# A layered graph kernel: engine orders rewritten, extra matmuls in the opening, one subtraction moved to GpSimd, batch 3's row sums split

### What does this kernel compute?

```python
h = jnp.maximum(_layernorm(x, axis=-1), 0.0)               # x: 32 x 256 x 1024, rows of 1024
x = x + _L0_gnn_ref(h, adj, L0_gnn_b1, adj, L0_gnn_b2)     # adj (256 x 256) serves as both weights
# in _L0_gnn_ref, per batch:
fv = x.mean(axis=1); nf = fv / jnp.linalg.norm(fv, axis=1, keepdims=True)
sim = nf[:, :, None] * nf[:, None, :]
_, idx = jax.lax.top_k(sim, kk + 1)                        # 8 neighbours, the first is dropped
adj = jnp.zeros((Bn, Nn, Nn), x.dtype).at[b_ix, r_ix, idx].set(1.0)
adj = jnp.maximum(adj, jnp.swapaxes(adj, 1, 2))            # symmetric, diagonal set to 1
h = jax.nn.relu(_gc(xr, adj, W1, b1))                      # _gc: einsum(adj / deg, x @ W.T + b)
h = _gc(h, adj, W2, b2)
```

### What was edited?

TensorE's opening gets 46 and 14 more unused matmuls, around the sums of batch 0, and its wait for batch 0's first normalized half; the sums of batches 0 and 3 are issued in two parts (`h_hi` rows, then `h_lo` rows), and batch 3's parts stand around the first-layer product of batch 1, half 0. The subtraction that makes `h_lo[0, 0]` goes from VectorE to GpSimd. The orders of ScalarE, VectorE and GpSimd are changed in the opening and in every pair. The number of useful operations stays.

```diff
@@ -488,30 +488,30 @@
                 high_h(s, 3, 0)
                 relu_half(s, 0, 0)
                 high_h(s, 3, 1)
+                count_positive(s, 0)
                 small_r8(s, 0)
                 relu_half(s, 0, 1)
-                count_positive(s, 0)
+                relu_tops(s, 0)
                 high_r(s, 0, 0)
-                relu_tops(s, 0)
                 copy_sums(s, 2)
+                high_r(s, 0, 1)
+                norm_h(s, 4, 0)
+                relu_half(s, 1, 0)
                 relu_tops(s, 1)
-                high_r(s, 0, 1)
-                relu_half(s, 1, 0)
-                norm_h(s, 4, 0)
                 high_r(s, 1, 0)
                 relu_half(s, 1, 1)
+                high_h(s, 4, 0)
                 norm_h(s, 4, 1)
+                high_h(s, 4, 1)
                 fix_cols(s, 0)
                 fix_cols(s, 1)
-                high_h(s, 4, 0)
-                high_h(s, 4, 1)
                 high_r(s, 1, 1)
 
             def opening():
                 one, two = Step(-2), Step(0)
                 norm_h(one, 2, 0)
+                norm_h(one, 2, 1)
                 high_h(one, 2, 0)
-                norm_h(one, 2, 1)
                 norm_h(one, 3, 0)
                 high_h(one, 3, 0)
                 norm_h(one, 3, 1)
@@ -523,28 +523,28 @@
                 high_h(two, 2, 0)
                 norm_h(two, 2, 1)
                 high_h(two, 2, 1)
+                norm_h(two, 3, 0)
                 count_positive(two, 0)
-                norm_h(two, 3, 0)
+                norm_h(two, 3, 1)
                 high_h(two, 3, 0)
-                norm_h(two, 3, 1)
                 high_h(two, 3, 1)
+                relu_half(two, 0, 0)
                 act.wait_ge(consts_done, 5)
                 small_r8(two, 0)
-                relu_half(two, 0, 0)
+                relu_half(two, 0, 1)
+                high_r(two, 0, 0)
+                high_r(two, 0, 1)
+                copy_sums(two, 2)
                 relu_tops(two, 0)
-                high_r(two, 0, 0)
-                copy_sums(two, 2)
-                relu_half(two, 0, 1)
                 relu_tops(two, 1)
-                high_r(two, 0, 1)
                 relu_half(two, 1, 0)
+                relu_half(two, 1, 1)
                 high_r(two, 1, 0)
-                relu_half(two, 1, 1)
                 norm_h(two, 4, 0)
-                high_r(two, 1, 1)
                 norm_h(two, 4, 1)
                 high_h(two, 4, 0)
                 high_h(two, 4, 1)
+                high_r(two, 1, 1)
                 fix_cols(two, 0)
                 fix_cols(two, 1)
 
@@ -579,6 +579,12 @@
                 pool.wait_ge(q["first_eps"], b + 1)
                 nc.gpsimd.tensor_tensor(rstd[:, g, e:e + 1], var_eps[:, e:e + 1], minus_half[:, e:e + 1], ALU.pow
                                         ).then_inc(q["first_pow"], 1)
+
+            def first_low(b, c):
+
+                pool.wait_ge(q["h_hi_ready"], C * b + c + 1)
+                nc.gpsimd.tensor_tensor(h_lo[:, b, c], h_f[:, b, c], h_hi[:, b, c].bitcast(F32), ALU.subtract
+                                        ).then_inc(q["h_lo_pool"], 1)
 
             def power(s, off):
 
@@ -633,8 +639,8 @@
             def pair(s):
                 low_h(s, 2, 0)
                 low_h(s, 3, 1)
+                keep_flag(s, 0)
                 fix_tops(s, -2)
-                keep_flag(s, 0)
                 power(s, 4)
                 fix_tops(s, -1)
                 gather(s, 2)
@@ -643,9 +649,10 @@
                 one, two = Step(-2), Step(0)
                 first_power(0)
                 first_power(1)
-                first_power(2)
+                first_low(0, 0)
                 pool.wait_ge(w_ready, 1)
                 nc.gpsimd.tensor_tensor(w_lo[:], w_t[:], w_hi[:].bitcast(F32), ALU.subtract).then_inc(w_ready, 1)
+                first_power(2)
                 first_power(3)
                 pool.wait_ge(q["h_lo_pool"], 2)
                 low_h(two, 2, 0)
@@ -906,6 +913,8 @@
             def first_low(b, c):
 
                 dve.wait_ge(q["h_hi_ready"], C * b + c + 1)
+                if c == b % 2:
+                    dve.wait_ge(q["h_lo_pool"], b)
                 nc.vector.tensor_tensor(h_lo[:, b, c], h_f[:, b, c], h_hi[:, b, c].bitcast(F32), ALU.subtract
                                         ).then_inc(q["h_lo_pool" if c == b % 2 else "h_lo_vec"], 1)
 
@@ -920,18 +929,17 @@
                 bn(zero, 5, 1)
                 bn_end(zero, 5)
                 first_variance(1)
-                first_low(0, 0)
+                first_shift(1)
                 first_high(0, 1)
-                first_shift(1)
                 bn(one, 4, 0)
+                bn(one, 4, 1)
                 bias_parts()
+                bn_end(one, 4)
                 first_low(0, 1)
-                bn(one, 4, 1)
                 first_low(1, 0)
-                bn_end(one, 4)
                 first_low(1, 1)
+                bn(one, 5, 0)
                 first_variance(2)
-                bn(one, 5, 0)
                 bn(one, 5, 1)
                 first_shift(2)
                 top_first(one, 2)
@@ -952,34 +960,34 @@
                 small_vectors(two, 0)
                 bn(two, 5, 0)
                 bn(two, 5, 1)
+                bn_end(two, 5)
+                variance(two, 4)
                 bn(two, 6, 0)
-                bn_end(two, 5)
                 low_r(two, 0, 0)
+                low_r(two, 0, 1)
                 top_first(two, 2)
-                variance(two, 4)
+                fix(two, 0)
                 top_drop(two, 2)
                 top_rest(two, 2)
-                low_r(two, 0, 1)
+                shift(two, 4)
                 top_next(two, 2)
-                shift(two, 4)
                 top_find(two, 2)
+                fix(two, 1)
                 top_clamp(two, 2)
                 low_r(two, 1, 0)
-                fix(two, 0)
-                fix(two, 1)
                 out_half(two, 0, 0)
 
             def pair(s):
+                low_h(s, 2, 1)
                 bn(s, 4, 1)
                 sum_top(s, 0)
                 out_half(s, -2, 1)
                 bn_end(s, 4)
+                copy_delta(s, 0)
+                small_vectors(s, 0)
                 low_r(s, -1, 1)
-                small_vectors(s, 0)
-                low_h(s, 2, 1)
+                sum_low(s, 2)
                 low_h(s, 3, 0)
-                sum_low(s, 2)
-                copy_delta(s, 0)
                 bn(s, 5, 0)
                 bn(s, 5, 1)
                 sum_low(s, 3)
@@ -990,10 +998,10 @@
                 variance(s, 4)
                 top_drop(s, 2)
                 out_half(s, -1, 1)
+                shift(s, 4)
                 top_rest(s, 2)
-                shift(s, 4)
+                top_next(s, 2)
                 least_flag(s)
-                top_next(s, 2)
                 fix(s, 0)
                 top_find(s, 2)
                 low_r(s, 0, 1)
@@ -1001,8 +1009,8 @@
                 low_r(s, 1, 0)
                 fix(s, 1)
                 out_first(s)
+                last_delta(s)
                 bn(s, 6, 0)
-                last_delta(s)
 
             def closing(s):
                 low_r(s, -1, 1)
@@ -1105,18 +1113,20 @@
                                                 start=(c == 0), stop=(c == C - 1))
                 last.then_inc(q["top_ready"], 1)
 
-            def sums(s, off):
+            def sums(s, off, parts=(0, 1)):
 
                 if not s.has(off, B):
                     return
                 e, sl = (s.k + off) % 2, (s.k + off) % HS
-                if e == 0 and s.has(off - 2, B):
+                if e == 0 and s.has(off - 2, B) and 0 in parts:
                     pe.wait_ge(q["fv_copied"], s.pair(off - 2, plus=1))
                 pe.wait_ge(q["h_hi_ready"], s.val(C, off, C))
                 summed = s.has(off - HS, B)
                 rows = [h_hi[:, sl, c] for c in range(C)]
                 rows += [lo_sum[e][:]] if summed else [h_lo[:, sl, c] for c in range(C)]
                 for n, y in enumerate(rows):
+                    if n // C not in parts:
+                        continue
                     if n == C and summed:
                         pe.wait_ge(q["lo_summed"], s.val(1, off, -LOOP0 - 1))
                     elif n == C:
@@ -1126,7 +1136,7 @@
                         last = nc.tensor.matmul(ps_fv[0:ROWS, nh * HALF:(nh + 1) * HALF], pick_row[:, e, :],
                                                 y[:, nh * HALF:(nh + 1) * HALF],
                                                 start=(e == 0 and n == 0), stop=(e == 1 and n == len(rows) - 1))
-                if e == 1:
+                if e == 1 and 1 in parts:
                     last.then_inc(q["fv_ready"], 1)
 
             def keep_busy(count):
@@ -1138,7 +1148,11 @@
                 one, two = Step(-2), Step(0)
                 pe.wait_ge(consts_done, 1)
                 keep_busy(90)
-                sums(one, 2)
```

(8 more changed lines are left out.)

### What does the profiler show before the change?

The page is one execution under the profiler, slowest core; times in us unless marked ns, Lnnn a source line. Parts: engine busy times, 40 slices in busy tenths (PEclk is TensorE's granted clock), DMA queues, the critical chain, the costliest instruction groups (busy, mean ns, idle before and its releaser), DMA issues.

```text
span 442.0 us, 7913 instructions
## 1 busy us (share of the span) xinstructions
PE 427.5 (97%) x2022; PEld 342.2 (77%) x2022; DVE 407.8 (92%) x690; ACT 351.7 (80%) x689; POOL 192.2 (43%) x582
## 2 busy tenths in 40 slices
PE   6798999999999999999999999999999999999996
PEld 6386778688787878878787887878788787878884
DVE  6989999999999999999999999999999999878454
ACT  3699978879798897979799797969979796994550
POOL 1243453625545452544554353464445346443112
PEclk9599999999999999999999999999999999999999
DMA  8910025264372627245270725427162632212225
GB/s 318 411 62 2 1 92 195 96 212 170 122 260 95 199 88 285 95 172 208 95 270 28 271 95 205 175 96 283 42 246 92 234 147 96 96 76 116 96 95 195
DMA packets 18346, 67.75 MB, mean 153 GB/s; under 512 B 1424, under 2 KB 1808, under 8 KB 18320
## 3 DMA queue, kind: packets, MB, share of 16 engines
q1 hardware_dynamic: 18320, 67.44, 41.5%
HBM read 33.88 MB, written 33.55 MB: 153 GB/s over the span
## 4 chain that ended last, share of the span: by engine, by line
PE 80%; DVE 9%; DMA 4%; issue 4%; ACT 2%; POOL 0%; DVEq 0%; POOLq 0%; SPq 0%; ACTq 0%
PE ps_main L1032 68%; PE ps_fv L1126 9%; DVE stats L721 3%; PE ps_top L1103 3%; DMA x_sb<-x_in 2%; DMA out<-x_sb 1%; DVE h_lo L809 1%; ACT h_f L413 1%; DVE lo_sum L828 1%; ACT h_hi L423 1%; PE ps_main L1043 1%; PE ps_fv L1032 1%; DVE found L698 1%; DVE sim_rest L687 1%; DVE top L693 1%
## 5 line engine op out<-in xcount | busy, mean ns | idle before, releaser
L472 ACT ACTIVATE r_f<-ps_main,relu_bias 128x1024 f32<-128x1024 f32 x64 | 71.3, 1114 | 51.3 <-PE ps_main L1032 46.1
L573 POOL TENSOR_TENSOR h_lo<-h_f,h_hi 128x1024 fp32r<-128x1024 f32 x30 | 76.6, 2553 | 63.4 <-ACT h_hi L423 63.2
L797 DVE SCALAR_TENSOR_TENSOR x_sb<-ps_main,bias,x_sb 128x1024 f32<-128x1024 f32 x62 | 78.9, 1274 | 7.5 <-PE ps_main L1032 6.1
L413 ACT ACTIVATE h_f<-x_sb,neg_mr,rstd 128x1024 f32<-128x1024 f32 x64 | 78.9, 1235 | 8.2 <-DVE neg_mr L740 8.2
L817 DVE SCALAR_TENSOR_TENSOR r_lo<-r_f,r,r_hi 128x1024 fp32r<-128x1024 f32 x64 | 81.9, 1279 | 0.5 <-ACT r_hi L482 0.3
L721 DVE BATCH_NORM_STATS2 stats<-x_sb 128x6 f32<-128x512 f32 x128 | 79.0, 676 | 2.8 <-DMA x_sb<-x_in 2.8
L1032 PE MATMUL ps_main<-h_hi,w_lo 128*128 128x512 f32 x256 | 80.4, 395 | 0.7 <-DVE x_sb L797 0.7
L1032 PE MATMUL ps_main<-h_hi,w_hi 128*128 128x512 f32 x256 | 79.2, 391 | 0.0
L600 POOL TENSOR_TENSOR cols<-h_hi,h_lo 128x2 f32 x256 | 41.3, 203 | 83.2 <-issue 48.5
L1032 PE MATMUL ps_main<-r_hi,w_lo 128*128 128x512 f32 x248 | 76.9, 391 | 0.0
L1032 PE MATMUL ps_main<-r_hi,w_hi 128*128 128x512 f32 x248 | 76.5, 390 | 0.0
(11 more groups left out here) (79 smaller groups left out, 492.6 us busy)
## 6 DMA issues: line engine op xcount, KB each, us to landing
x_sb<-x_in SPq DMA_DIRECT2D x30, 1024.0 KB, 5.1
out<-x_sb SPq DMA_DIRECT2D x30, 1024.0 KB, 4.3
x_sb<-x_in SPq DMA_DIRECT2D x4, 512.0 KB, 4.8
out<-x_sb SPq DMA_DIRECT2D x3, 512.0 KB, 2.7
out<-x_sb SPq DMA_DIRECT2D x2, 256.0 KB, 3.1
w_t<-w_t_in SPq DMA_DIRECT2D x1, 256.0 KB, 8.2
ident<-ident_in SPq DMA_DIRECT2D x1, 64.0 KB, 16.9
bias<-b_in SPq DMA_DIRECT2D x2, 1.0 KB, 7.8
```

What stands on the lines that cost most here:

```text
L413: nc.scalar.activation(h_f[:, bb % HS, c], x_sb[:, bb % XS, c], ACT.Relu, bias=neg_mr[:, g, e, c:c + 1], scale=rstd[:, g, e, c:c + 1], acc ...
L472: nc.scalar.activation(r_f[:, e, m], ps_main[:, m * N:(m + 1) * N], ACT.Relu, bias=relu_bias[:, g, m, e:e + 1], scale=1.0 / DEG ** 2, accu ...
L573: nc.gpsimd.tensor_tensor(h_lo[:, bb % HS, c], h_f[:, bb % HS, c], h_hi[:, bb % HS, c].bitcast(F32), ALU.subtract).then_inc(q["h_lo_pool"], 1)
L797: nc.vector.scalar_tensor_tensor(out=part, in0=half, scalar=bias2[:, m:m + 1], in1=part, op0=ALU.add, op1=ALU.add).then_inc(q["out_done"], 1)
```

### How fast was the old version?

| item | before |
|---|---|
| time, median of 3 runs | 443.42 us (443.27 to 443.97) |
| the profiled execution: time, span | 443.83 us, 442.0 us |
| mean granted TensorE clock | 0.988 of full speed |
| TensorE (PE) busy | 427.5 us, 97% |
| VectorE (DVE) busy | 407.8 us, 92% |
| ScalarE (ACT) busy | 351.7 us, 80% |
| GpSimd (POOL) busy | 192.2 us, 43% |
| chain that ended last | PE 80%, DVE 9%, DMA 4%, issue 4%, ACT 2% |

### What was expected?

From about 50 us TensorE was taken as the bound. Outcomes ran from a 1.3 us gain (0.6 kept, the 0.7 us wait gone) to a small loss, likeliest about 0.4 us gained: 443.0 us, range 441.6 to 444.7.

### Faster or slower?

Change in run time: +2.9%.

The changed kernel took 460.12 us (454.47 to 465.09, 4 runs) beside 443.70 us (443.27 to 444.46, 4 runs) for the kernel before. The ratio is 1.029, with a 95% interval of 1.020 to 1.038; it leaves out the two executions that lie more than 1.5% above the fastest (461.33 us, which is the profiled one, and 465.09 us). So the kernel became 3 to 4% slower, and its time, steady within 0.3% before, now spreads over 10 us. The span of the profiled execution is 459.5 us.

The account below looks back on a forecast made before the run.

Parts of the forecast that it names:

- In the pairs it can only keep that state or spoil it: Pairs, between 100 and 200 us: TensorE is busy all 100 us at full clock, so the change cannot gain there.
- The strongest way to the other side: Pairs: VectorE's new order brings 0.1 us waits in each of 15 pairs, stalling TensorE by 1.5 us, for 444.9 us.
- less slack: Each pair: VectorE's subtraction now stands ahead of the second output half, leaving that half less slack; no separate size given.
- Opening, sums 0.9 us sooner: Opening: extra matmuls keep full clock, so batches 0 and 1's sums end about 0.9 us sooner; 0.45 us counted.
- 0.6 us sooner: Opening: the second-layer products were expected to start about 0.6 us sooner than before.
- Batch 3's sums around the product: Opening: splitting batch 3's sums lets TensorE do a first-layer product where it waited 1.4 us for GpSimd's remainder.
- The 0.7 us wait for the output ahead of TensorE's product at 49.88 us: End of opening: VectorE's output write at 48.56 us ends this wait; write expected at 48.6 to 48.8, wait perhaps gone.

### Why was the prediction wrong?

The forecast was 443.0 us, within 441.6 to 444.7; measured were 460.12 us. The main cause is that VectorE's and GpSimd's full-size subtractions of `h_lo` came to overlap in the pairs, and that the one that starts second stands still until the first has ended. With all the new orders kept and only GpSimd's subtractions of the pairs cut to 64 of 1024 columns, the kernel took 449.04 us: of the 16.4 us lost against the kernel before, 11.3 came back. That share is rough, as the executions of the changed kernel range from 454.47 to 465.09 us, but even the fastest of them is 5.4 us slower. In that test 1.2 us of loss were left in the pairs, and 4.2 us in the opening.

With VectorE's pair order of before in the otherwise changed kernel, no subtraction of VectorE in the pairs was held either, and the kernel took 453.96 us. There every pair was longer by some 0.5 us for another reason: the products and VectorE's subtractions waited for ScalarE.

- **"In the pairs it can only keep that state or spoil it": right, but the spoiling was sized too small.** The strongest way to the other side was to be a wait of 0.1 us in each of 15 pairs, 444.9 us. It came as 2.1 to 2.3 us more on a single VectorE instruction, the subtraction now at the head of the pair, in 4 of 14 pairs of the profiled execution. With the sum of the top columns behind it, TensorE waited 1.7 to 2.3 us each time, and after two of the four waits the granted clock showed 0.61 and 0.57 for some 4 us. These four pairs cost 11.4 us, and the others 1.8 us together: 13.2 us where the prediction had nothing, or 1.5 us at the worst.
- **The step that failed: the moved subtraction was left at its duration from the trace of before.** The prediction gave the moved subtraction no new price, which leaves it at the 1.2 us that it had taken, and spoke of its new place only as "less slack" for the output half. In the trace of before, VectorE's subtractions in the pairs never waited for GpSimd, and that was a property of the order. VectorE's two ran from 80.89 to 83.23 us, its sum of `h_lo` from 83.16 to 84.37, and GpSimd's subtraction began at 83.31. It took 3.33 us where it takes 2.40 alone, so the hold was there to be read, on the engine that had the slack for it.
- **How close it is.** Starting 0.15 us after GpSimd, VectorE's subtraction took 3.33 us; starting 0.02 us ahead of it, 1.20 us. This is the likely reason why the executions now differ by 10 us, though only one of them was profiled: without such meetings in the pairs they differed by 1.6 us (the short GpSimd subtractions), and with one in every pair by 0.3 us (the kernel of 506.49 us, below). The one subtraction moved to the head of the pair in the kernel before gave 479.83 us; moved back from there in the changed kernel, behind the `r_lo` of the batch before, it gave 506.49 us, since the next subtraction then met GpSimd's in every pair. So no single moved line is "the" bad one: each order has its own meetings.
- **Opening, sums 0.9 us sooner: wrong in its size and sign, right in its means.** The clock stayed at 1.00 from 10 to 20 us, where it had been 0.67 and 0.50, and the first four sum matmuls took 1.13 us instead of 1.97. But the subtraction given to GpSimd started at 12.88 us and VectorE's rounding of `h_hi` at 12.91; the rounding took 2.88 us instead of 0.69 and ended at 15.79. The sums began at 15.84 instead of 13.26. Second-layer products began at 47.22 instead of 43.57, where 0.6 us sooner was forecast. Of about 4 us, the runs lay 0.7 to 1.4 us on this meeting: with that subtraction alone moved to GpSimd in the kernel before, the time grew by 0.75 us, and with it moved back to VectorE in the kernel of 506.49 us, 1.4 us came back. In that last kernel the sums began at 13.22 us again, and still the second product of the top columns began 1.6 us later than before. Its rows show two reasons. VectorE's next `h_lo` subtraction, now behind four statistics, began at 17.32 instead of 14.78 us, and the one after it met GpSimd's subtraction for `w_lo` and took 2.30 us. The changed kernel has this second meeting too, with 2.32 us, and TensorE waited 0.9 us for an `h_lo` behind it. What each of these costs alone was not tried.
- **Batch 3's sums around the product: right in kind, worth little.** TensorE's 1.4 us wait for GpSimd's remainder went, but 0.55 us for the first relu and 0.45 us for `r_f` ahead of the second-layer products came in its place. From the start of batch 3's sums to the second-layer products it was 8.74 us instead of 8.92.
- **The 0.7 us wait for the output ahead of TensorE's product at 49.88 us: forecast to vanish or stay, it grew to 1.2 us.**

The traces show which operations hold each other up. A VectorE subtraction (two tensors in SBUF) and a rounding copy of a whole tensor in fp32 were held. A `scalar_tensor_tensor` with one input in PSUM was not, and one with both tensors in SBUF was. In the kernel before, the first of these two ran its normal 1.27 us beside GpSimd's subtraction, while the other, `r_lo`, took 1.47 us instead of 1.27 and ended 1.09 us after GpSimd's (timelines of VectorE and GpSimd):

```profile
78.05 1.27 DVE L797 SCALAR_TENSOR_TENSOR x_sb<-ps_main,bias,x_sb 128x1024 f32<-128x1024 f32 x1
...
79.43 1.47 DVE L817 SCALAR_TENSOR_TENSOR r_lo<-r_f,r,r_hi 128x1024 fp32r<-128x1024 f32 x1
```

```profile
77.41 2.40 POOL L573 TENSOR_TENSOR h_lo<-h_f,h_hi 128x1024 fp32r<-128x1024 f32 x1
```

The Trainium skill, page "SBUF — State Buffer", section "Who interferes with whom", states that VectorE and GpSimd share one pair of ports, that a VectorE instruction with two SBUF inputs contends with a GpSimd instruction that reads SBUF, that copies and casts can contend as well, and that issue order, not op shape, decides who blocks. By that rule the traces agree: 3.33 us against 1.20 us for the same subtraction in the two issue orders, 2.88 us for the rounding, and 1.27 us for the operation that reads PSUM.

### What carries over to other kernels?

Before an order is changed on a pair of engines that can hold each other up, list for each of their large operations what the other runs at that moment, and give a moved one two prices, alone and behind the other. Here these are 1.2 us and up to 3.5 us. Slack measured in tenths of a us says nothing about such a swap, and a kernel whose order just avoids the overlap is fragile: keep the blocking operations of one engine together, ahead of the other's, as VectorE's order of before does, or bind them with a dependency, which was not tried here. A group whose mean duration grows while its shape and count stay is the first thing to look at in the profile after.

### What was not expected of the hardware?

- The waiting shows as busy time. VectorE's busy time rose from 407.8 to 419.0 us though it had one subtraction less to do, and a 3.33 us row of a subtraction holds 2.1 us of standing still; no wait is listed for it.
- The hold is in both directions and lasts for the instruction. GpSimd's mean for its subtraction was 2553 ns before and 2872 ns after, up to 3.47 us when VectorE's came first. VectorE's held subtractions ended 1.07 to 1.09 us after GpSimd's, with 1.2 us of work of their own. A GpSimd subtraction of 64 columns, 0.33 us alone, took 1.35 us when VectorE's of 1024 columns had begun 0.04 us ahead of it.
- A stall of TensorE can cost more than its length. In the changed kernel the waits of 2.27 and 2.02 us were followed by a granted clock of 0.61 and 0.57 over some 4 us, the ones of 1.74 and 1.72 us by full clock. The length of the wait alone does not decide: in the kernel before with only the one subtraction moved to the head of the pair, a wait of 1.97 us was followed by 0.73 over 4 us, and one of 2.05 us by full clock. What decides stays open.
